# LN3 and LN4 sums and ranks formed in PSUM banks, two small jobs moved to ScalarE, engine lists reordered

**Profile.** One profiled execution on the slowest core, in us unless ns is written; L12 is line 12 of the kernel. 1 busy time (PEld: TensorE's weight loads), 2 busy tenths in 40 slices (PEclk: granted clock), 3 DMA queues, 4 the chain that ended last, 5 costly groups with the idle time before them and its releaser, 6 DMA issues.

```text
span 762.1 us, 14258 instructions
## 1 busy us (share of the span) xinstructions
PE 619.8 (81%) x4379; PEld 518.7 (68%) x4379; DVE 621.4 (82%) x1336; ACT 447.0 (59%) x1538; POOL 566.7 (74%) x567
## 2 busy tenths in 40 slices
PE   4777889999999999999999999889677431988860
PEld 3655667888788878877877787768556431877750
DVE  6203699999999999999999999999997623699981
ACT  3157767787867868686786868677552120234430
POOL 5011268879789999998999999899999963177774
PEclk9789999999999999999999999999978775899995
DMA  5100000000010101001010100000000001233310
GB/s 163 50 28 28 28 2 29 1 28 29 1 39 4 44 1 43 30 15 39 5 43 6 38 15 15 26 5 15 1 14 15 1 32 54 66 105 110 100 57 20
DMA packets 22034, 25.69 MB, mean 34 GB/s; under 512 B 4560, under 2 KB 15275, under 8 KB 21960
## 3 DMA queue, kind: packets, MB, share of 16 engines
q1 hardware_dynamic: 16840, 14.08, 6.5%
q0 software_dynamic: 5120, 10.70, 4.3%
HBM read 15.68 MB, written 9.58 MB: 33 GB/s over the span
## 4 chain that ended last, share of the span: by engine, by line
POOL 46%; DVE 23%; PE 13%; issue 9%; ACT 6%; DMA 1%; SPq 0%; POOLq 0%; ACTq 0%; DVEq 0%
POOL pv L1549 25%; PE bank L445 10%; POOL rstd L1519 9%; POOL routed L1584 7%; DVE u L1203 5%; ACT x L819 3%; PE bank L449 3%; POOL prob L1531 2%; DVE u L1193 2%; DVE stats L1435 2%; DVE qk L1227 2%; DVE pv L1415 1%; DVE qk L1429 1%; DVE total L1267 1%; DVE root_sq L1461 1%
## 5 line engine op out<-in xcount | busy, mean ns | idle before, releaser
L1549 POOL TENSOR_TENSOR pv<-prob,v_tok 128x512 f32<-128x512 f32 x256 | 295.6, 1182 | 2.5
L1519 POOL TENSOR_TENSOR rstd<-var_eps,minus_half 128x4 f32<-128x4 f32 x80 | 86.8, 1085 | 91.5 <-ACT var_eps L793 91.3
L449 PE MATMUL bank<-ident,pv 128*128 128x128 f32 x1096 | 137.6, 278 | 12.2 <-ACT x4T L962 9.5
L1227 DVE TENSOR_TENSOR qk<-bank,q_tok 128x2048 f32<-128x2048 f32 x64 | 142.5, 2265 | 2.9 <-ACT v_tok L931 2.9
L449 PEld LDWEIGHTS bank<-ident,pv 128*128 128x128 f32 x1096 | 126.4, 145 | 25.4 <-issue 12.6
L1239 DVE TENSOR_REDUCE score<-qk 128x256 f32<-128x2048 f32 x64 | 142.9, 2274 | 0.0
L1597 POOL DMA_INDIRECT out<-pv,out_row x72 | 70.4, 978 | 47.9 <-ACT pv L1026 30.2
L1584 POOL DMA_INDIRECT routed<-x,dest x64 | 66.4, 1038 | 20.0 <-issue 17.3
L445 PE MATMUL bank<-bias,ones_bf 128*128 128x384 bf16 (+2 forms) x160 | 56.2, 351 | 21.7 <-DVE qk L1227 8.1
L445 PE MATMUL bank<-x1T,w 128*128 128x512 f32 x128 | 62.0, 611 | 2.6 <-ACT x1T L894 2.6
L445 PE MATMUL bank<-w,hT 128*128 128x128 f32 x512 | 59.8, 275 | 0.0
(11 more groups left out here) (234 smaller groups left out, 1425.7 us busy)
## 6 DMA issues: line engine op xcount, KB each, us to landing
y<-routed SPq DMA_DIRECT2D x72, 66.0 KB
xT<-in_L_attn_x SPq DMA_DIRECT2D x16, 256.0 KB, 2.7
x_tok<-in_x_rows SPq DMA_DIRECT2D x16, 256.0 KB, 3.0
out<-pv,out_row POOLq DMA_INDIRECT x72, 2.3
ew<-in_L_ffn_W POOLq DMA_DIRECT2D x2, 512.0 KB, 5.6
routed<-x,dest POOLq DMA_INDIRECT x64, 2.3
routed<-zero_rows SPq DMA_DIRECT2D x1, 528.0 KB, 4.5
w<-in_L_attn_W POOLq DMA_DIRECT2D x2, 256.0 KB, 3.3
```

The costliest lines, as they stand in the source:

```text
L449: return pe.matmul(out_, in_, ident[:], is_transpose=True, start=start, stop=stop, skip_group_check=True)
L1227: dve.tensor_tensor(qk[j % 2][:].rearrange("p (h g d) -> p h g d", h=HEADS, g=HEADS), k_view.unsqueeze(1).broadcast_to([P, HEADS, HEADS, HD]),
L1519: pool.tensor_tensor(rstd[k][:], var_eps[k][:], minus_half[:], ALU.pow).then_inc(rstd_ready[k], 1)
L1549: last = pool.tensor_tensor(pv[j][:, part * quarter * P:(part + 1) * quarter * P] .rearrange("p (g h d) -> p g h d", g=quarter, h=HEADS), ...
```

**Timings so far.**

| | us |
|---|---|
| median of 3 runs (lowest, highest) | 760.9 (760.21, 762.05) |
| the profiled execution's own time | 763.83 |
| its span | 762.1 |
| busy in the span: DVE, PE, POOL, ACT | 621.4, 619.8, 566.7, 447.0 |

**Computes.**

```python
# 8 x 1024 tokens, D = 128, 16 heads of 8
def linear_attention(x): ...      # elu+1 features, KV sums over a batch of 1024 tokens
def L0_attn(x):                   # linear attention + MLP of 4*128
    x = layer_norm(x + linear_attention(x), g1, beta1)          # LN1
    return layer_norm(x + relu(x @ W1 + b1) @ W2 + b2, g2, beta2)  # LN2
def L0_ffn(x): return tanh(x @ weight @ aux1 @ aux2 + bias)
def L1_attn(x): ...               # per token: softmax over the 16 x 16 head pairs
def L1_ffn(x): ...                # 8 experts, each token to its argmax
x = layernorm(x + L0_attn(x))     # LN3
x = layernorm(x + L0_ffn(x))      # LN4
x = layernorm(x + L1_attn(x))     # LN5
x = layernorm(x + L1_ffn(x))
```

**Change tried.**

- `ln2_rows` writes its result back into bank 0; `ln3_sum` reads it there and writes `u3`, at the end of the same step.
- The tanh is written in place in bank 0 and read there by `tanh_sum`; `t_tok` is gone.
- The ranks are added to `base` in place in bank 6; the product with `chosen` goes to a new tile `owned`.
- The token numbers in `x4` are advanced by ACT, ahead of the squares of LN5, and not by DVE in `places`.
- The two additions of the linear attention's epsilon (`attn_den`) go from DVE to ACT.
- `moments` and `square` are split into `minus_means`, the squares and `add_eps`, so that other work stands between them.
- The lists of all engines are new, and the waits for shared banks follow them; POOL's list now closes a step with what opened the next.

```diff
 # ScalarE
             def square(st, k, lag, src, dst):
...
                 if k == 5 and st.chunk(lag) >= 4:
                     act.wait_ge(scattered[st.buf(lag, 4)], 16 * TILES * (st.chunk(lag) // 4))
+                    numbers = x4[:, st.buf(lag, 4), :, ID_COL]
+                    act.activation(numbers, numbers, ACT.Identity, bias=four_chunks[:, 0:1])
...
+            def attn_den(st):
...
+                act.activation(den[:, 0:3 * HEADS].rearrange("p (j h) -> p j h", h=HEADS), num3[:, :, P:], ACT.Identity,
+                               bias=eps_attn[:, 0:1])
+                act.activation(den[:, 3 * HEADS:], num1[:, P:], ACT.Identity, bias=eps_attn[:, 0:1]
+                               ).then_inc(den_ready, 1)
...
-                st.wait(act, x2_t_ready, LAG_TANH, before=1)
-                act.activation(t_tok[:], bank[0][:], ACT.Tanh).then_inc(t_ready, 1)
+                act.activation(bank[0][:], bank[0][:], ACT.Tanh).then_inc(t_ready, 1)
 # VectorE
                 for j in range(TILES):
-                    last = dve.scalar_tensor_tensor(tile(u3, j), tile(bank[0], j), rstd[2][:, j:j + 1], g2_rows[:],
-                                                    ALU.mult, ALU.mult)
+                    last = dve.scalar_tensor_tensor(tile(bank[0], j), tile(bank[0], j), rstd[2][:, j:j + 1],
+                                                    g2_rows[:], ALU.mult, ALU.mult)
                 last.then_inc(t3_ready, 1)
...
-                    last = dve.scalar_tensor_tensor(tile(u3, j), tile(u3, j), 1.0, tile(x_tok[st.buf(LAG_TANH)], j),
+                    last = dve.scalar_tensor_tensor(tile(u3, j), tile(bank[0], j), 1.0, tile(x_tok[st.buf(LAG_MLP)], j),
                                                     ALU.mult, ALU.add, accum_out=row_sum[3][:, j:j + 1])
                 last.then_inc(u3_ready, 1)
...
-                    last = dve.scalar_tensor_tensor(tile(x2_t, j), tile(x2, j), 1.0, tile(t_tok, j), ALU.mult, ALU.add,
+                    last = dve.scalar_tensor_tensor(tile(x2_t, j), tile(x2, j), 1.0, tile(bank[0], j), ALU.mult, ALU.add,
...
-                dve.tensor_tensor(place[:], place[:], chosen[:].rearrange("p (j e) -> p j e", e=EXPERTS),
+                dve.tensor_tensor(owned[:], place, chosen[:].rearrange("p (j e) -> p j e", e=EXPERTS),
                                   ALU.mult).then_inc(place_step, 1)
...
-                    dve.tensor_scalar(x4[:, 2 * (k % 2):2 * (k % 2) + 2, :, ID_COL],
-                                      x4[:, 2 * (k % 2):2 * (k % 2) + 2, :, ID_COL], float(4 * CHUNK), None,
-                                      ALU.add).then_inc(ids_next, 1)
...
             def body(st):
-                softmax_inv(st.back(), 1)
-                ln3_sum(st)
-                attn_den(st)
                 attn_z(st)
...
                 ln2_rows(st)
                 softmax_total(st, 1)
+                softmax_inv(st, 1)
+                ln3_sum(st)
 # TensorE
                 elif f == 1:
-                    st.after(pe, (t_ready, LAG_TANH))
+                    st.after(pe, (x2_t_ready, LAG_TANH), (gate_read, LAG_GATE), (qk_ready, LAG_HEADS, 0, TILES, 2),
+                             (u3_ready, LAG_MLP, 1), (h_act, LAG_MLP, 1, FF, 2))
...
             def body(st):
+                s5_mm(st.back())
+                mlp_out(st.back(), 0)
+                v_in(st.back())
+                mlp_out(st.back(), 1)
+                mlp_out(st.back(), 2)
+                mlp_out(st.back(), 3)
+                x3T_mm(st.back())
+                q_in(st.back())
+                kv_sums(st.back())
                 x4T_mm(st)
                 heads_qkv(st, 0)
                 linear_attn(st)
                 o_sums(st, 0)
+                rank_mm(st)
+                o_sums(st, 1)
                 heads_qkv(st, 1)
-                o_sums(st, 1)
                 attnT_mm(st)
-                rank_mm(st)
...
 # GpSimd
             def body(st):
+                scatter(st.back())
+                probs(st.back(), 0, LAG_HEADS)
+                weigh(st.back(), 0, LAG_HEADS, (0, 1))
+                rsqrt_of(st.back(), 4, LAG_TANH)
+                weigh(st.back(), 0, LAG_HEADS, (2, 3))
+                rsqrt_of(st.back(), 5, LAG_OUT)
+                weigh(st.back(), 1, LAG_HEADS, (0, 1))
+                rsqrt_of(st.back(), 2, LAG_MLP)
...
```

More of the change, by code:

```diff
@@ L50, in runs, with back @@
         return 0 <= self.s - lag < self.chunks
-    def back(self):
-        return Step(self.s - 1, self.chunks)
+    def back(self, n=1):
+        return Step(self.s - n, self.chunks)
     def chunk(self, lag):
@@ L82, in steps @@
 def steps(chunks):
-    return [Step(s, chunks) for s in range(chunks + LAG_ROUTE)]
+    return [Step(s, chunks) for s in range(chunks + LAG_ROUTE + 1)]
 def build(nc, t, x_rows, out, routed):
@@ L117, in build @@
         prefer = sb("prefer", [P, EXPERTS])
+        four_chunks = sb("four_chunks", [P, 1])
+        eps_attn = sb("eps_attn", [P, 1])
         wq, wk, wv, wo = (sb(n, [P, P]) for n in ("wq", "wk", "wv", "wo"))
@@ L178, in build @@
         x2T = sb("x2T", [P, CHUNK])
-        t_tok = sb("t_tok", [P, CHUNK])
         x2_t = sb("x2_t", [P, CHUNK])
@@ L234, in build @@
         region = sb("region", [P, EXPERTS])
-        place = sb("place", [P, PAIR, EXPERTS])
+        owned = sb("owned", [P, PAIR, EXPERTS])
         dest = [sb(f"dest{i}", [P, PAIR], I32) for i in range(2)]
@@ L325, in build @@
         zeros_set, zeros_in = sem("zeros_set"), sem("zeros_in")
-        ramps_made, ids_set, ids_next = sem("ramps_made"), sem("ids_set"), sem("ids_next")
+        ramps_made, ids_set = sem("ramps_made"), sem("ids_set")
         scattered = [sem(f"scattered{i}") for i in range(4)]
@@ L509, in v_in @@
                 wait_x(st)
-                st.after(pe, (h_act, LAG_MLP, 0, FF, 1), (v_ready, LAG_IN, 1))
+                st.after(pe, (h_act, LAG_MLP, 0, FF, 1), (oT_ready, LAG_OUT), (x4T_ready, LAG_GATE),
+                         (v_ready, LAG_IN, 1))
                 for j in range(TILES):
@@ L540, in linear_attn @@
                 st.after(pe, (k_ready, LAG_IN, 1), (attn_ready, LAG_MLP, 1))
-                st.after(pe, (x3T_ready, LAG_TANH, 1), (attn_ready, LAG_MLP, 1))
+                st.after(pe, (x3T_ready, LAG_TANH, 1), (qk_ready, LAG_HEADS, 1, TILES, 1), (attn_ready, LAG_MLP, 1))
                 for j in range(TILES):
@@ L573, in mlp_in @@
                     st.wait(pe, x1T_ready, LAG_MLP)
-                    st.after(pe, (q_ready, LAG_IN, 1), (normed[5], LAG_OUT, 1))
+                    st.after(pe, (q_ready, LAG_IN, 1), (normed[5], LAG_OUT, 1), (h_act, LAG_MLP, 1, FF, 3))
                 elif f == 1:
-                    st.after(pe, (t_ready, LAG_TANH))
+                    st.after(pe, (x2_t_ready, LAG_TANH), (gate_read, LAG_GATE), (qk_ready, LAG_HEADS, 0, TILES, 2),
+                             (u3_ready, LAG_MLP, 1), (h_act, LAG_MLP, 1, FF, 2))
                 elif f == 2:
-                    st.after(pe, (oT_ready, LAG_OUT), (v_ready, LAG_IN, 1))
+                    st.after(pe, (oT_ready, LAG_OUT), (x4T_ready, LAG_GATE), (v_ready, LAG_IN, 1),
+                             (h_act, LAG_MLP, 1, FF, 1))
                 mm(h_bank[f][:], w1[:, f * P:(f + 1) * P], x1T[:], True, True).then_inc(h_psum, 1)
@@ L583, in mlp_out @@
                     return
-                st.wait(pe, h_act, LAG_MLP, per=FF, short=FF - 1 - max(f, 1))
+                st.wait(pe, h_act, LAG_MLP, per=FF, short=FF - 1 - f)
                 if f == 0:
+                    st.after(pe, (h_act, LAG_MLP, 0, FF, 2), (x2_t_ready, LAG_TANH), (gate_read, LAG_GATE),
+                             (qk_ready, LAG_HEADS, 0, TILES, 2), (u3_ready, LAG_MLP, 1))
                     mm(bank[0][:], ones_bf[:, 0:P], row3_by_tile("b2"), start=True)
@@ L597, in x2T_mm @@
                 st.wait(pe, normed[3], LAG_TANH)
-                st.after(pe, (qk_ready, LAG_HEADS, 0, TILES, 3), (x2T_ready, LAG_TANH, 1))
+                st.after(pe, (qk_ready, LAG_HEADS, 0, TILES, 3), (qk_ready, LAG_HEADS, 1, TILES),
+                         (x2T_ready, LAG_TANH, 1))
                 turn4(bank[4], x2).then_inc(x2T_psum, 1)
@@ L604, in tanh_mm @@
                 st.wait(pe, x2T_ready, LAG_TANH)
-                st.after(pe, (gate_read, LAG_GATE), (qk_ready, LAG_HEADS, 0, TILES, 2), (t3_ready, LAG_MLP, 1))
+                st.after(pe, (gate_read, LAG_GATE), (qk_ready, LAG_HEADS, 0, TILES, 2), (u3_ready, LAG_MLP, 1),
+                         (h_act, LAG_MLP, 1, FF, 2), (x2_t_ready, LAG_TANH, 1))
                 mm(bank[0][:], ones_bf[:, 0:P], row3_by_tile("btanh"), start=True)
@@ L622, in heads_qkv @@
                 if j == 0:
-                    st.after(pe, (qk_ready, LAG_HEADS, 1, TILES), (x2T_ready, LAG_TANH, 1))
+                    st.after(pe, (qk_ready, LAG_HEADS, 1, TILES), (x2T_ready, LAG_TANH, 1),
+                             (qk_ready, LAG_HEADS, 1, TILES, 3))
                 elif j == 1:
```

(137 more changed lines are left out.)

**Estimate beforehand.** DVE, PE and POOL all stand near the 32.9 us per chunk, POOL closing the chain of waits and PE capping the gain. 0.9 us for each of 15 periods gives 13.5 us, hence 747 us, between 733 and 764.

**Outcome.** Change in run time: -1.6%.

| | before | after |
|---|---|---|
| median of 4 runs, us (lowest, highest) | 761.5 (760.2, 762.9) | 749.5 (747.9, 750.3) |
| ratio, 95% interval | | 0.984 [0.9814, 0.9866] |
| the profiled execution, us; its span | 763.8; 762.1 | 750.3; 748.5 |

The account below looks back on a forecast made before the run.

Parts of the forecast that it names:

- the chain: LN3's sum on DVE, reading a bank, shortens the path from LN2's `rstd` to LN3's by 1.5 us, above POOL's 1.25 us wait.
- 13.5 us forecast: Total gain claimed for the full pipeline: 0.9 us for each of 15 periods, with the expert tail unchanged.
- the cap by PE: In the full pipeline PE's work stays, so 32.9 - 31.6 leaves at most 1.3 us a period, not all usable.
- DVE's small jobs: Rank operations (two of about 1 us every second period) and epsilon additions (0.35 us) leave DVE; with the sum about 2.7 us.
- The rival: Bank 0 held longer delays MLP and heads products; PE stalls 2 us a period, ending near 772 us; chance of slower 0.19.

**Why the prediction was right, and where it was not.**

The main cause is LN3's sum. With its input in bank 0 and nothing else changed but the waits that go with it the kernel took 740.6 us against 762.3 (ratio 0.9712 [0.9668, 0.9756]); with this one operand put back in SBUF the changed kernel took 759.1 us instead of 749.5. With both inputs in SBUF 17 of 36 sums took 1.13 to 1.25 us, all of them begun just after an instruction of GpSimd; with one input in the bank all 40 took 0.23 to 0.29 us.

- **Right: the chain.** The prediction said that POOL's 1.25 us of idle time a period is a wait for LN3's second moment, which starts with LN3's sum, and that a sum with one input in a bank takes about 0.34 us instead of 0.72, about 1.5 us a period less. The sum takes 271 ns. With it alone POOL's wait for `var_eps` falls from 11.3 us in 300 to nothing, and the period, read from the reciprocal `z` that each period has once, from 33.3 to 31.8 us (z of chunks 8 and 16 start at 245.3 and 512.0 us before, at 239.4 and 493.9 with it): 1.5 us. That is more than the wait of 1.25; POOL's own busy time fell too, from 30.7 to 30.0 us a period.
- **Right in sum, in part by luck: 13.5 us forecast, 11.9 measured** (747 and 749.5 us). The parts differ. Forecast was 0.9 us for each of 15 periods and nothing elsewhere; the profiled executions show 1.1 us for each of 15 and 3.0 us lost in the drain. The two misses have opposite signs.
- **The term that was mis-sized: the cap by PE.** It said that PE's work stays, that 32.9 - 31.6 leaves 1.3 us a period, and that not all of it can be used. 32.9 us was the width of two windows, and not the period: two chunks take 66.7 us, not 65.8. Read over six periods, from the z of chunk 7 to that of chunk 13, the slack was of the forecast size all the same: a period of 33.3 us with PE busy 32.1. What failed is the rest. The period fell by 1.4 us with the whole change and by 1.5 with the sum alone, all of that slack and more, and PE was then busy 31.4 us of 31.9 and of 31.8. Its work did not quite stay; why its busy time fell by 0.7 us was not taken apart.
- **Missed: the new lists and the drain.** The prediction looked at GpSimd's list alone, whose cyclic order does hardly change (one `rstd` moves behind one `pv` pair), and had no price for the other lists or the drain. In the full pipeline the new lists alone change nothing (481.8 us from the first to the last z, as before). In the drain the profiled executions show 4.0 us more without any move (127.6 us against 123.6 from the last z to the last scatter) and 3.1 us more with all moves (126.6 against 123.5). One place is traced: the gate's products stand behind the transposes of `x2` in TensorE's list, and ScalarE's list has the gates' copy ahead of the copy of `x2T`, which therefore waits. With the gate's products ahead of the transposes the kernel took 744.6 us instead of 749.5, the copy came 2.1 us sooner and the drain was 2.1 us shorter; the other way round, in the kernel with the sum alone and the old lists, the copy came 2.5 us later and the drain was 3.9 us longer (744.1 us against 740.6, intervals overlapping). Each of these drains is read from a single execution, and executions of one kernel differ by up to 5.0 us; what the rest of the lists costs stays open.
- **Half right: DVE's small jobs.** The prediction counted them as relief for DVE: with the sum about 2.7 us a period. DVE's busy time fell by 2.1 us a period, from 32.48 to 30.35. With the old lists and the sum in the bank the small jobs bring nothing beside the sum (745.6 us with all moves, 740.6 with the sum alone, intervals overlapping); with the new lists and the sum in SBUF they are worth 7.2 us (766.3 us without any move, 759.1 with all but the sum). A likely reason is PE, which in the first pair has only 0.4 us a period left; no run shows it.
- **The rival did not come.** It said that bank 0, held longer, would stall PE by 2 us a period and end near 772 us. The bank is held longer in the kernel with the sum alone too, PE was busy 98.7% of its six periods, and it is the fastest of all at 740.6 us.

So one operand gains about 22 us, of which the rest of the change gives some 9 back: 740.6 us for that operand alone, 749.5 us for everything.

**What to carry to other kernels.**

When VectorE and GpSimd are both busy, look at the mean of each VectorE operation beside that of a like one with an input in a bank: 718 against 343 ns for the same shape pointed to the whole gain here, and it pays where the slow operation lies on a chain that the bounding engine waits for. Read the period from the same event in two distant periods, not from windows. A new order of the lists has to be read in the fill and in the drain as well: there the copy of `x2T`, behind the gates' copy in ScalarE's list, was ready 3.4 us before its turn came.

**What the runs showed of the hardware.**

How the sum got slow is in the timeline of before:

```profile
409.04 0.33 DVE L1203 SCALAR_TENSOR_TENSOR u<-u,x_tok 128x128 f32<-128x128 f32 x1
409.20 1.09 POOL L1531 TENSOR_TENSOR prob<-prob_e,inv_total 128x512 f32<-128x512 f32 x1
...
409.31 1.13 DVE L1203 SCALAR_TENSOR_TENSOR u<-u,x_tok 128x128 f32<-128x128 f32 x1
...
410.37 2.46 POOL L1549 TENSOR_TENSOR pv<-prob,v_tok 128x512 f32<-128x512 f32 x2
```

The sum that starts 0.16 us ahead of POOL's `prob` takes 0.33 us; the next one meets `prob` under way, takes 1.13 us and ends at 410.44 us, 0.15 us after that instruction. So the mean of 718 ns is a mixture: of the 36 sums from 200 to 500 us, 17 took 1.13 to 1.25 us, each started 0.1 to 0.2 us after a POOL instruction began; the other 19 took 0.23 to 0.35 us and started in the last 0.2 us of one, or no later than the next. With the input in the bank, and nothing else changed, all 40 took 0.23 to 0.29 us, also those that started after a POOL instruction. It goes the other way too: at 405.53 us a `rstd` took 1.45 us instead of 1.01, while DVE's `score - top`, both inputs in SBUF, ran from 404.47 to 406.12. The Trainium skill (SBUF — State Buffer, "SBUF: two separate sides") says that VectorE and GpSimd share a pair of ports as an exclusive lock, taken by a VectorE operation with two SBUF inputs against a GpSimd operation that reads SBUF, and held for the whole instruction. The trace agrees, with 0.33 and 1.13 us. Taking one operation out of the conflict does not end it: in the changed kernel `score - top`, with both inputs in SBUF, takes 1067 ns in the mean, where it took 898.

TensorE's clock in the drain was not expected either. In after, 16 transposes took 1.95 us at 526.7 us, and 3.65 us at 537.0, after PE had stood 3.3 us. The window between shows a mean of 0.60, most of it at the lower of the two levels, 1.2 GHz:

```profile
530.00:540.00 10.00, 7.25 (x30) 6.41 (x31) 8.62 (x9) 2.33 (x6) 9.45 (x10) 0.60 0.02 8
```

With the gate's products ahead of the transposes of `x2`, PE stood 2.95 us there, the same window shows 0.66, and the 16 transposes behind take 3.03 us, still above the 1.95 us before the stand.
